# Earlier tile loads, moved warming products and one VectorE wait per unit in an attention and mixture-of-experts kernel

### What does this kernel compute?

```python
x = x + _layernorm(attention(_layernorm(x)))
# the part around the change:
xf = _layernorm(x).reshape(M, H)
t = xf * rsqrt(mean(xf * xf) + EPS) * norm_w
logits = t @ gate_w.T + gate_b
vals, idx = top_k(logits, 4)
G = zeros((M, E)).at[arange(M)[:, None], idx].set(softmax(vals))
h = einsum('mh,eoh->emo', t, w1) + b1[:, None, :]
a, b = minimum(h[..., ::2], 7.0), clip(h[..., 1::2], -7.0, 7.0)
act = a * sigmoid(1.702 * a) * (b + 1.0)
y = einsum('emi,edi->emd', act, w2) + b2[:, None, :]
delta = einsum('me,emd->md', G, y)
out = x + _layernorm(xf + delta)
```

### What does the change do?

It does four things. The first three tile loads are issued directly one after another, with their addresses read and the first biases loaded before the wait for the last rows, and the three small loads of marks behind them. The products of ones at the first seam become 30 in place of 12, and wait for the rows of the last tile but one instead of the last. At the second seam there are 8 after the gates' transposes, ahead of the wait for `b2_ready`, and 8 in place of 20 where they stood. In the third stage VectorE waits once per unit, for its last sum, before the statistics of its tiles.

```diff
-    WARM_START, WARM_STAGE, WARM_END = 26, 12, 20
+    WARM_START, WARM_STAGE, WARM_END = 26, 30, 8
+    AHEAD = 3
...
-            def load_tile(m, c):
+            def addresses(m, c):
+
                 s = m * RING + c
...
+                return (sp.value_load(step_row[0:1, bass.ds(s, 1)], min_val=0, max_val=ROW_MAX),
+                        sp.value_load(step_mark[0:1, bass.ds(s, 1)], min_val=0, max_val=2 * (E - 1)))
+
+            def load_rows(m, c, at):
+
+                wait(sp, h_done, 2 * (m * RING + c - DATA + 1))
                 sp.dma_start_transpose(uT2[:, c % DATA], rows[bass.ds(at, T), 0:D].bitcast(F16)
                                        ).then_inc(tile_loaded[c % DATA], 16)
 
+            def load_marks(m, c, at, at_mark):
+
                 wait(sp, result_sent[c], 32 * m)
+                own = rows[bass.ds(at, T), D:ROW][:, bass.ds(at_mark, 2)].rearrange("(h p) d -> p h d", p=P)
                 sp.dma_start(marks[:, c], own).then_inc(marks_loaded[c], 16)
 
+            def load_biases(m, c):
+
+                s = m * RING + c
+                wait(sp, b_ready, s - RING // 2)
+                sp.dma_start(bias_ring[:, c:c + RING // 2, :],
+                             step_biases[:, bass.ds(s, RING // 2), :]).then_inc(bias_loaded[c // (RING // 2)], 16)
+
+            def load_tile(m, c):
+                if not live(m * RING + c):
+                    return
+                at, at_mark = addresses(m, c)
+                load_rows(m, c, at)
+                load_marks(m, c, at, at_mark)
                 if c % (RING // 2) == 0:
...
+                    load_biases(m, c)
 
             sp.wait_ge(w_low, 3 * E)
-            for c in range(RING):
+            load_biases(0, 0)
+            places = [addresses(0, c) for c in range(AHEAD)]
+            all_sent()
+            for c in range(AHEAD):
+                load_rows(0, c, places[c][0])
+            for c in range(AHEAD):
+                load_marks(0, c, *places[c])
+            for c in range(AHEAD, RING):
                 load_tile(0, c)
...
-            pe.wait_ge(rows_sent[(B - 1) % 2][TB - 1], 16 * TOP * len(range((B - 1) % 2, B, 2)))
+            pe.wait_ge(rows_sent[(B - 1) % 2][TB - 2], 16 * TOP * len(range((B - 1) % 2, B, 2)))
             keep_busy(WARM_STAGE, bank[6])
...
                 last.then_inc(gates_turned, 1)
+            keep_busy(WARM_END, bank[7])
             pe.wait_ge(b2_ready, 1)
             pe.wait_ge(gates_copied, B)
...
                 for i, n in enumerate(unit):
-                    dve.wait_ge(ffn_summed, n + 1)
-                    apart(dve)
+                    if i == 0:
+                        dve.wait_ge(ffn_summed, unit[-1] + 1)
+                        apart(dve)
                     last = dve.bn_stats(stats[:, i, :], sum_of(n))
```

More of the change, by code:

```diff
@@ L482, in load_tile @@
+            def load_tile(m, c):
[4 more added lines that the diff above has]
+                load_marks(m, c, at, at_mark)
                 if c % (RING // 2) == 0:
-                    wait(sp, b_ready, s - RING // 2)
-                    sp.dma_start(bias_ring[:, c:c + RING // 2, :],
-                                 step_biases[:, bass.ds(s, RING // 2), :]).then_inc(bias_loaded[c // (RING // 2)], 16)
+                    load_biases(m, c)
```

### Where does the old version spend its time?

How to read it: one execution, slowest core, us unless ns; L and a number is a source line. 1 busy time by engine, 2 the same in 40 slices (tenths; PEclk the granted TensorE clock), 3 DMA queues, 4 the chain that set the end, 5 groups by cost and what they waited for, 6 DMA issues and landing times.

```text
span 598.8 us, 15097 instructions
## 1 busy us (share of the span) xinstructions
PE 527.0 (88%) x3993; PEld 449.8 (75%) x3994; DVE 459.1 (77%) x1177; ACT 311.9 (52%) x716; POOL 383.1 (64%) x304
## 2 busy tenths in 40 slices
PE   8998988979275539999999999999999999995993
PEld 4786977958154327888888888888888888883772
DVE  6348796874863316999999999999999999986475
ACT  1455554747253322555556656656565565554344
POOL 1002777777777750878888878888878878875000
PEclk9999999999555558999999999999999999997998
DMA  7942463655599954989898999898999899911973
GB/s 271 370 160 83 148 262 115 196 214 166 193 326 343 345 199 75 130 128 119 119 137 121 140 124 142 125 135 119 128 131 125 127 127 138 126 11 39 386 280 140
DMA packets 162549, 101.20 MB, mean 169 GB/s; under 512 B 118833, under 2 KB 148929, under 8 KB 162001
## 3 DMA queue, kind: packets, MB, share of 16 engines
q1 hardware_dynamic: 133616, 65.06, 44.2%
q0 software_dynamic: 28896, 35.70, 31.5%
HBM read 26.57 MB, written 57.18 MB: 140 GB/s over the span
## 4 chain that ended last, share of the span: by engine, by line
PE 65%; DVE 12%; POOL 10%; issue 5%; ACT 3%; DMA 2%; SPq 1%; DVEq 0%; ACTq 0%; POOLq 0%
PE bank L1060 34%; PE bank L1073 17%; POOL expert_rows L548 10%; PE bank L855 6%; PE bank L1126 2%; PE bank L1125 2%; DVE X L1206 2%; PE bank L978 1%; PE bank L867 1%; DVE stats L1149 1%; PE bank L1005 1%; DVE X L1163 1%; ACT area L589 1%; DMA X<-in_L_attn_x 1%; DVE W L1319 1%
## 5 line engine op out<-in xcount | busy, mean ns | idle before, releaser
L569 POOL DMA_INDIRECT result_sums<-area,marks x158 | 254.9, 1613 | 73.5 <-ACT area L787 42.6
L1060 PE MATMUL bank<-area,W 128*128 128x256 f16 x1896 | 220.2, 273 | 1.2 <-DMA area<-expert_rows 1.2
L1060 PEld LDWEIGHTS bank<-area,W 128*128 x1896 | 185.7, 98 | 23.6 <-issue 2.0
L548 POOL DMA_INDIRECT expert_rows<-area,row_i x128 | 125.6, 981 | 91.7 <-DVE area L1304 54.8
L1073 PE MATMUL bank<-W,area 128*128 x948 | 116.4, 273 | 1.2 <-ACT area L787 1.2
L1073 PEld LDWEIGHTS bank<-W,area 128*128 128x128 f16 x948 | 92.6, 98 | 12.5 <-issue 1.8
L787 ACT ACTIVATE area<-bank,marks 128x256 f32<-128x256 f32 x158 | 74.7, 473 | 49.4 <-PE bank L1073 47.4
L1436 DVE TENSOR_SCALAR bank<-bank,bias_ring 128x256 f32<-128x256 f32 x158 | 69.8, 488 | 29.7 <-PE bank L1060 28.7
L589 ACT ACTIVATE area<-area 128x512 f16<-128x512 f32 x79 | 49.7, 630 | 60.7 <-DVE area L1456 57.0
L1436 DVE TENSOR_SCALAR area<-bank,bias_ring 128x256 f32<-128x256 f32 x158 | 68.6, 475 | 0.4 <-PE bank L1060 0.4
L777 ACT ACTIVATE bank<-bank 128x512 f32<-128x512 f32 x79 | 46.0, 582 | 31.2 <-DVE bank L1436 31.2
(11 more groups left out here) (176 smaller groups left out, 551.7 us busy)
## 6 DMA issues: line engine op xcount, KB each, us to landing
raw<-in_L_ffn_w SPq DMA_DIRECT2D x32, 256.0 KB
W<-result_sums SPq DMA_DIRECT2D x12, 512.0 KB, 9.3
expert_rows<-zero_rows SPq DMA_DIRECT2D x17, 288.0 KB
X<-in_L_attn_x SPq DMA_DIRECT2D x8, 512.0 KB, 8.0
raw<-in_L_ffn_w SPq DMA_DIRECT2D x32, 128.0 KB
result_sums<-zero_rows SPq DMA_DIRECT2D x1, 4096.0 KB, 16.0
result_sums<-X SPq DMA_DIRECT2D x4, 1024.0 KB, 5.1
out<-W SPq DMA_DIRECT2D x6, 512.0 KB, 2.6
```

Of the source, the lines that this page charges most:

```text
L548: pool.indirect_dma_start(rows, bass.IndirectOffsetOnAxis(ap=row_i[:, side, j * TOP + k:j * TOP + k + 1], axis=0), stage[:, side, j, :], N ...
L569: pool.indirect_dma_start(sums[c % 2], bass.IndirectOffsetOnAxis(ap=marks[:, c, h, 0:1].bitcast(U32), axis=0), y_t[:, c % RESULTS, h, :], ...
L1060: last = pe.matmul(to, of, uT2[:, c % DATA, 2 * u_part + h, :], start=(n == 1), stop=(n == 3 * C))
```

### What were the times without the change?

| what | value |
|---|---|
| median of three runs | 600.1 us |
| the profiled execution | 600.63 us, its span 598.8 us |
| mean granted TensorE clock over the span | 0.921 of full speed |
| busy: TensorE / VectorE / GpSimd / ScalarE | 88% / 77% / 64% / 52% |
| TensorE busy and granted clock, 240 to 300 us | 60.00 us of 60, 1.00 |
| granted clock 226 to 227 us / 227 to 228 / 228 to 229 | 0.50 / 0.56 / 1.00 |
| products of ones at the first seam | 12, from 221.94 us, 5.28 us |
| products of ones at the second seam | 20, from 551.15 us, 6.66 us |
| granted clock 551 to 555 us / 555 to 556 / 556 to 557 | 0.50 / 0.72 / 1.00 |
| VectorE's last step of the split biases (`b2_ready`) | starts at 549.34 us, 0.28 us |
| first sum product of unit 0 / of unit 2 | 557.76 us / 561.22 us |

### What did the forecast say?

The prediction took TensorE to bound the second stage, loads of sums the second seam and a loop the third stage. Gains of 2.1 and 1.5 us against 5.0 lost turned 600.1 into 601.5 us, range 598.4 to 603.8.

### What happened to the run time?

Run time went up by 0.7%.

The changed kernel took 605.11 us (median of six runs, 603.63 to 605.47) against 600.16 us for the kernel before (six runs, 599.5 to 602.74). The ratio is 1.007, with a 95% interval of 1.005 to 1.0089: slower by about 4 us, at least 3.0 and at most 5.3. The profiled execution took 605.17 us, its span 603.3 us (before 600.63 and 598.8).

The account below looks back on a forecast made before the run.

Parts of the forecast that it names:

- The single wait puts three statistics, about 1.0 us, inside the loop: Third stage: three statistics that ran ahead of the last sum follow it, about 1.0 us inside a 4.3 us loop.
- It closes for about five units (the first of six has slack): 5.0 us lost: Third stage: the lengthened loop costs time in about five of six units, 5.0 us lost in all.
- Whatever starts that stage earlier moves its end by as much: Second stage: TensorE is busy without a gap, so an earlier start, about 2.1 us, moves the end equally.
- the wait of 1.2 us: First seam: TensorE's wait for the third tile's load goes with three loads in a row, 1.2 us gained.
- 0.6 us of clock: First seam: earlier ones bring the clock up before the first tile lands, 0.6 us gained.
- 0.3 us of ones past the landing: First seam: 0.3 us gained for the ones that ran past the first tile's landing.
- only about 1.5 are kept: Second seam: ones end about 3 us sooner, but TensorE meets the loads of the sums; about 1.5 us gained.

Follow-up runs that it names:

- the first four experiments: Changed kernel with per-tile waits back, 599.52 us; kernel before with only the single wait, 607.09, only the first seam changed, 599.61, only the second, 601.93.

### Why was the prediction wrong?

The main cause of the slower time is VectorE's single wait per unit in the last stage. There a unit's last sum, its statistics, ScalarE's scaling and the bank that this frees for the next unit's last sum form a loop. The single wait moved three statistics from ahead of the last sum to behind it, into the loop, and its period went from 4.32 to 5.31 us. With only that wait put back to one per tile the changed kernel took 599.52 us instead of 605.11 (in another series of runs; the ratio to the kernel before in the same series fell from 1.007 to 0.9975); with only that wait changed, the kernel before took 607.09 us instead of 601.49. With two statistics behind the last sum the period was 4.65 us, with one 4.32 us.

The prediction was 601.5 us, 598.4 to 603.8; 605.11 us lies above the range. Step by step:

- **The single wait puts three statistics, about 1.0 us, inside the loop: right.** 0.99 us per turn. The size of the whole term was low. "It closes for about five units (the first of six has slack): 5.0 us lost" became 5.85 us from unit 2 to the end. The slack of the first unit was taken to hold the added 1.0 us. It held 0.13: the bias product of tile 12, which had waited for nothing before, now waited 0.70 us for ScalarE and lost 0.86 us (from 1.32 us ahead to 0.46 ahead), and five full steps of 0.99 us came behind it.
- **"Whatever starts that stage earlier moves its end by as much": wrong, and the largest miss, 2.0 of the 2.1 us.** For TensorE it held: 2.10 us earlier at the start of the stage and at its end. But the last stage waits for GpSimd's last send to land, not for TensorE. GpSimd's first send came only 0.86 us earlier and its last 0.90 us, and that last one took 3.84 us until the loads were issued, where it had taken 3.01 us. At the loads 0.07 us were left. GpSimd's first send waits for ScalarE's first scaling, which comes in order behind VectorE's and ScalarE's work on the first three tiles; that work began only 0.80 us earlier (at 228.23 instead of 229.03 us) and took equally long in both kernels, so TensorE's wait for the third tile was no part of it. After it the results came every 3.62 us instead of 3.93, faster than GpSimd's 3.70 us for the two sends of a step, and GpSimd fell from 0.9 to over 2.6 us behind ScalarE and stayed there. That isn't bound to happen: with the first seam changed alone, in one profiled execution, GpSimd followed ScalarE at 0.78 us and the 2.4 us gained at the seam were all there when the loads were issued. The measured time of that kernel was 599.61 us against 601.49, ratio 0.9983 (0.9953 to 1.0013), a gain that its runs don't separate from none.
- **The size of the gain at the first seam, 2.1 us from three terms (the wait of 1.2 us, 0.6 us of clock, 0.3 us of ones past the landing): the first two right, the third low.** The products of the first three tiles took 8.09 us instead of 9.81, 1.72 us less where the first two terms had 1.8. Counted from the last send of rows the whole gain was 2.2 to 2.8 us in three profiles (the changed kernel, the changed kernel with one wait per tile, the first seam changed alone); in the changed kernel the first tile's products started 6.62 us after that send instead of 7.68, which is 1.06 us where the prediction had 0.3 (0.49 and 0.79 us in the two others). That TensorE stood just 2.10 us earlier in the span, as forecast, is luck: 2.78 us gained, less 0.68 us by which the last send of rows came later in that execution.
- **At the second seam "only about 1.5 are kept" of 3 us: close, for the changed kernel.** Counted from the first load of sums, unit 2 started 9.47 us later instead of 10.72: 1.25 us kept. Its second load landed 9.2 us after the first was issued, as the prediction read it, and the missing 0.25 us are the time by which TensorE, at half clock, came to it after its landing. With this seam changed alone it was less: that load was issued later in the row and landed 10.1 us after the first was issued, unit 2 started only 0.31 us earlier, and the time didn't move (601.93 us against 601.49, ratio 0.9994 to 1.0033, which leaves no room for 1.5 us). Why the loads went out more slowly there is not shown.

Nothing was said in the prediction of the clock at the second seam. In the changed kernel TensorE stood for 2.85 us before unit 0, and the granted clock fell from 1.00 to 0.50 from 556 to 559 us; the first two units took 559.90 - 554.62 = 5.28 us instead of 561.22 - 557.76 = 3.46 us. Before, the 20 products of ones ran on until the sums of unit 0 had landed, and in them the clock rose from 0.50 (551 to 555 us) to 1.00 (from 556 us), so unit 0 found the full clock. The half clock wasn't the cause of the slower time, since with VectorE's waits for every tile put back the same thing happened (3.47 us of wait, half clock) and the kernel took 599.52 us.

The terms add up. The forecast had 2.1 us gained where the loads of the sums are issued, 1.5 us from there to unit 2, and 5.0 us lost after it; the trace has 0.07, 1.25 and 5.85 us. That is 2.03 + 0.25 + 0.85 = 3.1 us of the 3.6 us by which the median missed. The other 0.5 us is the starting point: the forecast was counted from 600.1 us, and the profiled execution of the kernel before, from which the differences are taken, took 600.63.

What stays open is what decides where GpSimd settles. It was 0.78 us behind ScalarE through most of the stage in the three profiles with the old first seam and in one with the early loads, and 2.63 us behind in the four others with the early loads. In several it waited for landings of its own earlier sends near the start of the stage; no run here forces one place or the other. Open too is why SyncE issued the loads of the sums 3.75 to 4.09 us after the last send in the four profiles with the long lag and 2.84 to 3.01 us after it in the others.

### What carries over to other kernels?

Before waits are merged, look at what the engine does between them: work that runs while another engine still produces the last piece cost nothing here, and a merged wait puts it behind that piece. In a loop over buffers it then costs that time in every turn, 0.33 us for each statistic here; if waits are to be saved, wait for the last piece but one and for the last, which took 600.27 us here (ratio to the kernel before on its chip 0.9972) where the single wait took 605.11 (1.007). Fewer waits in themselves gained nothing that these runs can tell: with one wait per tile the ratio was 0.9975. And when a stage is made to start earlier, follow the engine whose last work the next stage waits for; where ones are shortened, look whether TensorE then stands before its data lands: here it stood 2.85 us and came back at half clock, which cost 0.26 us at most, as the loads set the pace.

### What did the runs show of the hardware that had not been expected?

**GpSimd's sends have two lengths, by where they start.** Between 301 and 499 us of the changed kernel, 51 sends of results started while VectorE ran its subtraction of 128 x 512 elements, both of whose inputs lie in SBUF, and took 1.76 us in the mean, 48 of them over 1.7; the 50 that started elsewhere took 1.55 us, none over 1.56. In the kernel before it was 43 sends at 1.72 us and 58 at 1.55 us. One of each kind in the changed kernel, with the subtraction:

```profile
360.00 0.68 DVE L1464 TENSOR_TENSOR area<-area 128x512 f16<-128x512 f32 x1
...
360.34 1.77 POOL L588 DMA_INDIRECT result_sums<-area,marks  x1 [0.30 <-issue]
...
362.41 1.55 POOL L588 DMA_INDIRECT result_sums<-area,marks  x1 [0.30 <-issue]
```

With 0.30 us between sends a pair takes 1.77 + 1.55 + 0.60 = 3.92 us, and a step takes 3.93 us on TensorE. So a GpSimd that is behind has nothing to catch up with as long as one send of each pair meets the subtraction, which fits the constant lag of 2.63 us. Where neither does, the pair takes 3.70 us and the lag shrinks: in the kernel before, near 490 us, from 1.75 to 1.10 us in three steps, by 0.22 us in each. The Trainium skill says on its page "SBUF — State Buffer", in "Who interferes with whom", that a VectorE instruction with two SBUF inputs contends with a GpSimd instruction that reads SBUF; the two lengths agree with that if a send counts as one that reads SBUF. The same section of the Trainium skill infers of the descriptor generation of a DMA on GpSimd that such an instruction doesn't hold it up, and here the sends that started during one took 0.2 us longer. That the subtraction lengthens the sends is read from their coincidence alone; neither this nor that it holds the lag was tried by an experiment. The page "Perfetto Trace Analysis" of the Trainium skill, in "GPSIMD Engine Instruction", advises to time GpSimd by the distance of starts instead of spans; the starts say the same here, 362.41 - 360.34 = 2.07 us after the long one and 1.85 us after the short one before it (358.49 us).

**Reading three addresses ahead can itself become the chain.** In the profile of the kernel with three statistics ahead of the last sum and one behind it, run on another chip than the first four experiments, the last weights were ready at 219.7 us, some 2.8 us later than in the changed kernel, and SyncE reads the addresses only after them. Its first biases went out at 219.82 us, the first transposing load at 225.12 us, 5.0 us after the last send of rows (220.12 us) instead of 2.7. Part of this, 0.8 us, is a later landing of the rows (223.42 us); the load still went out 1.70 us after it, where it goes out 0.19 us after it in the changed kernel, and the chain that ends at it runs through the six reads, from 220.44 to 224.39 us. The kernel with two statistics ahead and two behind, on the same chip, shows the same (219.78 and 225.12 us); whether the chip or the execution made the weights late is not shown. The first `second` product came 16.9 us after that send, where the profiles with the early weights had 14.6 to 15.1 and the kernel before 17.3: most of the gain at the first seam was gone.

```profile
219.82 0.57 SPq L488 DMA_DIRECT2D bias_ring<-step_biases  x1
225.12 4.10 SPq L475 DMA_TRANSPOSE area<-expert_rows  x3
```
